# A decoder kernel walks the same instructions in another order

### What does this kernel compute?

```python
...
def _delta_rule_chunkwise(q, k, v, beta, chunk=CHUNK):
    b, h, L, dk = q.shape
    dv = v.shape[-1]
    n = L // chunk
    q = _l2norm(q)
    k = _l2norm(k)
    v = v * beta[..., None]
    kb = k * beta[..., None]
    qc, kc, vc, kbc = (t.reshape(b, h, n, chunk, -1) for t in (q, k, v, kb))
    A = jnp.einsum('bhncd,bhned->bhnce', kbc, kc)
    eye = jnp.eye(chunk, dtype=q.dtype)
    T = eye + jnp.tril(A, -1)
    inv = jax.scipy.linalg.solve_triangular(T, jnp.broadcast_to(eye, T.shape), lower=True, unit_diagonal=True)
    u = inv @ vc
    w = inv @ kbc
    strict = jnp.triu(jnp.ones((chunk, chunk), dtype=bool), 1)

    def step(S, xs):
        q_i, k_i, u_i, w_i = xs
        att = jnp.where(strict, 0.0, jnp.einsum('bhcd,bhed->bhce', q_i, k_i))
        u_adj = u_i - jnp.einsum('bhck,bhkd->bhcd', w_i, S)
        o = jnp.einsum('bhck,bhkd->bhcd', q_i, S) + att @ u_adj
        S = S + jnp.einsum('bhck,bhcd->bhkd', k_i, u_adj)
        return (S, o)
    mv = lambda t: jnp.moveaxis(t, 2, 0)
    S0 = jnp.zeros((b, h, dk, dv), dtype=q.dtype)
    S, outs = jax.lax.scan(step, S0, (mv(qc), mv(kc), mv(u), mv(w)))
    out = jnp.moveaxis(outs, 0, 2).reshape(b, h, L, dv)
    return (out, S)
...
```

### What does the change do?

Only the text `ORDER` is replaced. Both lists hold the same 1,775 steps, each once, so no engine gains or loses an instruction; the order of the steps on each engine and the dealing of the PSUM banks follow from the new list. The whole list is written anew. Shown here are the stretches with the delta rule of groups 0 and 1, and of groups 4 and 5:

```diff
--- before.py
+++ after.py
@@ -36,88 +36,95 @@
 
 
 ORDER = """
...
-f_cnt/3 f_gl/3 b_x.0/0 b_qn/1 b_tr/2 f_hid.4/3 b_k/2 f_hid.5/3 c_nb/6 c_park/6 f_gw/3 b_ks/2 b_x.1-4/0 b_gg/1 b_x.5/0
-b_v/2 b_vs/2 b_sh/2 b_x.6-7/0 b_k2/2 c_nb/7 c_park/7 b_x.8/0 f_e.0-2/3 b_ez/2 b_x.9-10/0 f_e.3/3 b_fir.3/1 b_vT/2
-b_x.11-12/0 f_e.4/3 b_x.13-16/0 f_e.5/3 f_d.0/3 b_x.17-18/0 b_q/2 b_qs/2 b_x.19-22/0 b_kk/1 b_q2/2 b_ag/1 b_sol/1
-f_d.1-2/3 b_x.23-27/0 f_d.3-5/3 f_out/3 f_na/3 b_x.28-61/0 b_xo/0 b_fir.0/2 b_x.0/1 b_fir.1-2/2 b_x.1-2/1 b_tr/3 b_v/3
-b_k/3 b_x.3/1 b_ss/2 b_vs/3 b_sh/3 b_q/3 b_ks/3 b_k2/3 b_qn/2 b_gg/2 b_x.4-8/1 b_qs/3 b_fir.3/2 b_ez/3 b_u.0/0 b_q2/3
-b_x.9-14/1 b_kk/2 b_ag/2 b_sol/2 b_x.15/1 b_p.0/0 b_ss/3 b_vT/3 b_u.1/0 b_x.16-53/1 b_p.1/0 b_fir.0-2/3 b_x.54-55/1
-b_u.2/0 b_fir.3/3 b_x.56-61/1 b_xo/1 b_x.0-4/2 b_p.2/0 b_qn/3 b_gg/3 b_x.5-6/2 b_u.0/1 b_at/0 b_p.0/1 b_x.7-11/2
-b_u.3/0 b_kk/3 b_ag/3 b_us/0 b_sol/3 b_o/0 b_x.12-13/2 b_u.1/1 b_x.14-40/2 b_p.1/1 b_oT/0 b_x.41/2 b_u.2/1 b_x.42-61/2
-b_xo/2 b_x.0-2/3 b_p.2/1 b_at/1 b_oF/0 b_u.3/1 b_us/1 b_r.0/0 b_u.0/2 b_x.3/3 b_r.1/0 b_x.4-37/3 b_p.0/2 b_x.38-39/3
-b_o/1 b_lg/0 b_u.1/2 b_x.40-52/3 b_lt/0 b_oT/1 b_p.1/2 b_x.53-61/3 b_xo/3 b_w/0 b_mx.0-3/0 b_u.2/2 b_p.2/2 b_at/2
...
-b_ez/7 b_x.2-57/5 b_u.0/4 b_p.0/4 b_x.0-2/6 b_x.58-61/5 b_xo/5 b_x.3-5/6 b_ss/7 b_fir.0-2/7 b_x.6/6 b_u.1/4 b_x.7-12/6
-b_qn/7 b_x.13-25/6 b_p.1/4 b_gg/7 b_x.26-28/6 b_fir.3/7 b_x.29-32/6 b_u.2/4 b_kk/7 b_ag/7 b_p.2/4 b_at/4 b_sol/7
-b_u.0/5 b_u.3/4 b_us/4 b_x.33/6 b_p.0/5 b_x.34-50/6 b_x.0-3/7 b_u.1/5 b_x.51-52/6 b_o/4 b_p.1/5 b_x.4-6/7 b_oT/4
-b_x.7/7 b_u.2/5 b_x.53-57/6 b_oF/4 b_x.58-61/6 b_xo/6 b_x.8-16/7 b_r.0/4 b_p.2/5 b_at/5 b_u.0/6 b_u.3/5 b_us/5
...
+f_d.0-5/2 f_mu/3 b_q2/1 b_ss/1 f_out/2 c_fa/7 b_x.0/0 f_na/2 b_fir.1-2/1 f_cnt/3 b_tr/2 b_x.1-4/0 f_gl/3 b_qn/1 c_nb/6
+b_x.5/0 b_k/2 b_x.6-8/0 b_v/2 f_hid.4-5/3 b_x.9/0 b_gg/1 b_x.10-14/0 c_park/6 b_x.15-17/0 b_vs/2 b_x.18-21/0 b_ks/2
+b_k2/2 b_fir.3/1 f_gw/3 f_e.0-2/3 b_kk/1 b_x.22-23/0 f_e.3/3 b_x.24-27/0 f_e.4/3 b_x.28/0 f_e.5/3 f_d.0-1/3
+b_x.29-34/0 b_q/2 b_qs/2 b_sh/2 b_x.35-36/0 f_d.2-3/3 b_x.37-38/0 b_q2/2 b_ez/2 f_d.4-5/3 b_fir.0/2 f_out/3 b_vT/2
+b_x.39-42/0 b_ag/1 b_sol/1 b_x.43-45/0 b_fir.1/2 b_x.46-47/0 c_nb/7 b_x.48/0 c_park/7 f_na/3 b_x.49-55/0 b_x.0/1
+b_x.56-58/0 b_fir.2/2 b_x.1-3/1 b_x.59/0 b_x.4-6/1 b_ss/2 b_x.60/0 b_x.7-8/1 b_x.61/0 b_xo/0 b_x.9-11/1 b_tr/3 b_v/3
+b_q/3 b_vs/3 b_x.12-14/1 b_qn/2 b_x.15/1 b_fir.3/2 b_sh/3 b_gg/2 b_x.16-18/1 b_qs/3 b_u.0/0 b_x.19-20/1 b_kk/2
+b_x.21-26/1 b_p.0/0 b_ez/3 b_x.27-28/1 b_ag/2 b_x.29/1 b_vT/3 b_x.30-31/1 b_u.1/0 b_x.32-37/1 a_load/6 b_x.38-41/1
+b_k/3 b_ks/3 b_p.1/0 b_q2/3 b_x.42/1 b_fir.0/3 b_x.43-47/1 b_sol/2 b_x.48-51/1 b_x.0/2 b_x.52/1 b_x.1/2 b_x.53/1
+b_x.2/2 b_x.54/1 b_x.3-4/2 b_x.55-57/1 b_x.5/2 b_x.58/1 b_k2/3 b_fir.1/3 b_x.59-60/1 b_x.6/2 b_u.2/0 b_x.7/2 b_x.61/1
+b_x.8/2 b_xo/1 b_x.9-23/2 b_ss/3 b_qn/3 b_x.24-27/2 b_fir.2-3/3 b_p.2/0 b_at/0 b_x.28/2 b_gg/3 b_x.29-39/2 b_u.0/1
+b_p.0/1 b_kk/3 b_x.40-45/2 b_u.3/0 b_u.1/1 b_us/0 b_x.46-47/2 b_p.1/1 b_o/0 b_x.48-54/2 b_ag/3 b_x.55-58/2 b_sol/3
+b_x.0/3 b_x.59/2 b_x.1/3 b_u.2/1 b_x.60/2 b_x.2-4/3 b_oT/0 b_x.61/2 b_x.5-11/3 b_p.2/1 b_xo/2 b_x.12-16/3 b_oF/0
+b_x.17-24/3 b_at/1 b_x.25-26/3 b_u.3/1 b_us/1 b_x.27-30/3 b_r.0/0 b_x.31-35/3 b_u.0/2 b_x.36-37/3 b_o/1 b_p.0/2
+b_r.1/0 b_u.1/2 b_x.38-41/3 a_load/7 b_x.42-60/3 b_lg/0 b_lt/0 b_p.1/2 b_w/0 b_mx.0/0 b_x.61/3 b_xo/3 b_u.2/2 b_oT/1
+b_mx.1-3/0 b_p.2/2 b_oF/1 b_ac/0 b_ms/0 b_at/2 b_r.0/1 b_u.3/2 b_u.0/3 y_k/0 b_us/2 b_o/2 b_on/0 b_nF/0 b_p.0/3 b_wo/0
+a_load/4 b_oT/2 b_na/0 b_r.1/1 b_u.1/3 y_tr/0 b_lg/1 b_p.1/3 y_q/0 b_u.2/3 y_sc/0 b_p.2/3 b_at/3 y_v/0 b_lt/1 y_ex/0
...
+b_x.16-17/5 b_ag/6 b_x.18-20/5 b_vT/7 b_x.21-30/5 b_sol/6 b_x.31-36/5 b_u.0/4 b_x.37-40/5 b_p.0/4 b_ks/7 b_k2/7
+b_x.41-42/5 b_q2/7 b_ss/7 b_x.0/6 b_x.43/5 b_ez/7 b_fir.0-1/7 b_u.1/4 b_x.1-3/6 b_x.44-45/5 b_x.4/6 b_x.46-47/5
+b_x.5/6 b_x.48-51/5 b_fir.2/7 b_x.6-9/6 b_x.52-59/5 b_x.10-11/6 b_p.1/4 b_x.60-61/5 b_x.12/6 b_xo/5 b_x.13-20/6
+b_fir.3/7 b_x.21-26/6 b_qn/7 b_gg/7 b_x.27-30/6 b_u.2/4 b_kk/7 b_p.2/4 b_x.31-32/6 b_at/4 b_u.0/5 b_ag/7 b_x.33-35/6
+b_u.3/4 b_us/4 b_x.36/6 b_p.0/5 b_x.37/6 b_sol/7 b_x.38-50/6 b_o/4 b_u.1/5 b_x.51-53/6 b_oT/4 b_x.54-55/6 b_p.1/5
+b_x.56-57/6 b_x.0/7 b_x.58/6 b_x.1-3/7 b_x.59/6 b_x.4-7/7 b_x.60-61/6 b_x.8-11/7 b_oF/4 b_x.12-19/7 b_u.2/5 b_xo/6
+b_x.20-27/7 b_r.0/4 b_x.28-33/7 b_p.2/5 b_at/5 b_u.0/6 b_u.3/5 b_x.34-36/7 b_p.0/6 b_x.37-44/7 b_r.1/4 b_us/5
...
```

More of the change, by code:

```diff
@@ L69 @@
[L69 to L73, removed]
@@ L99 @@
-b_ez/7 b_x.2-57/5 b_u.0/4 b_p.0/4 b_x.0-2/6 b_x.58-61/5 b_xo/5 b_x.3-5/6 b_ss/7 b_fir.0-2/7 b_x.6/6 b_u.1/4 b_x.7-12/6
-b_qn/7 b_x.13-25/6 b_p.1/4 b_gg/7 b_x.26-28/6 b_fir.3/7 b_x.29-32/6 b_u.2/4 b_kk/7 b_ag/7 b_p.2/4 b_at/4 b_sol/7
-b_u.0/5 b_u.3/4 b_us/4 b_x.33/6 b_p.0/5 b_x.34-50/6 b_x.0-3/7 b_u.1/5 b_x.51-52/6 b_o/4 b_p.1/5 b_x.4-6/7 b_oT/4
-b_x.7/7 b_u.2/5 b_x.53-57/6 b_oF/4 b_x.58-61/6 b_xo/6 b_x.8-16/7 b_r.0/4 b_p.2/5 b_at/5 b_u.0/6 b_u.3/5 b_us/5
-b_x.17-34/7 b_p.0/6 b_r.1/4 b_o/5 b_u.1/6 b_lg/4 b_x.35-44/7 b_oT/5 b_x.45/7 b_lt/4 b_p.1/6 b_x.46/7 b_oF/5
@@ L104 @@
-b_x.47-50/7 b_w/4 b_mx.0-2/4 b_u.2/6 b_x.51-61/7 b_xo/7 b_mx.3/4 b_r.0/5 b_p.2/6 b_ac/4 b_ms/4 b_at/6 b_r.1/5 b_u.3/6
-b_us/6 b_u.0/7 b_on/4 b_lg/5 b_o/6 b_p.0/7 y_v/4 b_u.1/7 b_oT/6 b_lt/5 b_nF/4 b_p.1/7 b_wo/4 b_w/5 b_mx.0/5 b_u.2/7
-b_oF/6 b_na/4 b_mx.1-3/5 b_p.2/7 b_at/7 y_tr/4 y_k/4 y_q/4 b_ac/5 b_ms/5 b_u.3/7 b_us/7 y_sc/4 y_ex/4 b_r.0-1/6 y_pT/4
-b_o/7 b_lg/6 b_on/5 b_nF/5 b_oT/7 b_lt/6 y_k/5 y_pv/4 b_oF/7 b_w/6 b_mx.0-1/6 y_na/4 b_mx.2-3/6 b_ac/6 b_ms/6 b_r.0/7
-g_tr/4 b_on/6 b_r.1/7 b_wo/5 g_h.0-1/4 g_b0/4 g_lg/4 b_nF/6 b_na/5 b_lg/7 g_d.0/4 b_wo/6 g_h.2/4 g_b1/4 g_h.3/4 g_wd/4
@@ new lines @@
+x_v/1 x_pT/0 a_c/3 x_ex/1 a_kt/7 a_err/6 x_pv/0 x_pT/1 a_s1/3 s_y x_na/0 a_na/2 s_g1 x_pv/1 a_err/7 a_dots/6 x_hF/0
+x_tr/2 x_na/1 c_q/0 x_q/2 x_hF/1 c_sc/0 c_ex/0 c_v/7 x_v/2 x_sc/2 a_out/3 s_g2 c_pT/0 x_ex/2 c_q/1 a_na/3 c_pv/0
+c_na/0 x_pT/2 a_c/6 c_sc/1 a_dots/7 x_tr/3 c_hF/0 c_w1/0 c_ex/1 a_s1/6 x_pv/2 c_ft/0 x_q/3 s_g3 x_na/2 a_c/7 c_pT/1
+x_v/3 x_sc/3 c_fa/0 a_s1/7 x_ex/3 a_out/6 x_hF/2 a_out/7 c_pv/1 c_nb/0 c_q/2 x_pT/3 f_tr/0 x_pv/3 a_na/6 a_na/7 f_lg/0
+c_sc/2 c_ex/2 x_tr/6 x_tr/7 f_lt/0 f_mu/0 c_na/1 f_hid.0-1/0 x_na/3 f_hid.2-5/0 c_hF/1 f_cnt/0 c_pT/2 x_hF/3 f_gl/0
@@ new lines @@
+c_w1/1 x_q/6 x_q/7 c_q/3 x_sc/6 x_ex/6 x_v/6 x_sc/7 c_ft/1 f_gw/0 x_v/7 c_sc/3 f_e.0-1/0 c_ex/3 c_pv/2 f_e.2-4/0
+c_fa/1 f_d.0/0 c_pT/3 c_na/2 f_d.1-3/0 x_ex/7 f_e.5/0 c_hF/2 x_pT/6 c_pv/3 c_nb/1 f_d.4-5/0 x_pT/7 a_load/2 a_load/3
+f_out/0 x_pv/6 c_na/3 f_tr/1 f_lg/1 f_lt/1 f_na/0 x_na/6 x_pv/7 f_mu/1 b_tr/0 f_hid.0-1/1 x_hF/6 c_hF/3 b_v/0
+f_hid.2/1 x_na/7 c_q/6 f_cnt/1 x_hF/7 c_w1/2 c_sc/6 f_gl/1 b_k/0 c_q/7 b_q/0 f_hid.3/1 b_ks/0 b_k2/0 c_w1/3 f_gw/1
+c_ft/2 b_qs/0 b_q2/0 f_hid.4-5/1 b_vs/0 f_e.0-3/1 c_fa/2 b_ss/0 c_ex/6 b_sh/0 b_ez/0 s_g4 f_d.0-2/1 f_e.4-5/1 c_sc/7
@@ new lines @@
+f_d.3/1 c_ft/3 c_nb/2 f_d.4-5/1 f_out/1 c_pT/6 c_ex/7 f_tr/2 c_pv/6 b_qn/0 b_gg/0 c_fa/3 c_na/6 b_vT/0 b_fir.0-1/0
+f_lg/2 b_fir.2/0 f_na/1 f_lt/2 f_mu/2 c_pT/7 c_hF/6 f_hid.0-2/2 c_nb/3 c_pv/7 b_tr/1 c_w1/6 f_tr/3 f_hid.3/2 c_na/7
+f_cnt/2 b_v/1 f_hid.0/3 b_vs/1 b_k/1 f_hid.4-5/2 c_ft/6 b_q/1 b_vT/1 b_sh/1 f_gl/2 b_qs/1 c_fa/6 c_hF/7 b_fir.3/0
+b_ez/1 f_lg/3 b_kk/0 f_lt/3 f_gw/2 f_hid.1-3/3 c_w1/7 b_fir.0/1 f_e.0-5/2 b_ag/0 b_sol/0 b_ks/1 b_k2/1 c_ft/7
+f_d.0-5/2 f_mu/3 b_q2/1 b_ss/1 f_out/2 c_fa/7 b_x.0/0 f_na/2 b_fir.1-2/1 f_cnt/3 b_tr/2 b_x.1-4/0 f_gl/3 b_qn/1 c_nb/6
@@ new lines @@
+a_load/4 b_oT/2 b_na/0 b_r.1/1 b_u.1/3 y_tr/0 b_lg/1 b_p.1/3 y_q/0 b_u.2/3 y_sc/0 b_p.2/3 b_at/3 y_v/0 b_lt/1 y_ex/0
+y_pT/0 b_oF/2 b_w/1 b_mx.0/1 a_y/4 b_mx.1-2/1 y_pv/0 a_ga/4 b_mx.3/1 b_r.0/2 y_na/0 b_r.1/2 g_tr/0 b_ac/1 b_ms/1
+b_u.3/3 b_us/3 a_km/4 b_lg/2 g_b0/0 g_lg/0 a_s0/4 a_kt/4 b_o/3 b_on/1 g_wd/0 g_h.0-2/0 y_v/1 g_b1/0 b_nF/1 b_oT/3
+a_err/4 y_k/1 a_dots/4 b_oF/3 b_lt/2 b_w/2 b_mx.0-2/2 g_d.0/0 b_wo/1 b_mx.3/2 a_load/5 b_na/1 b_ac/2 b_r.0/3 b_ms/2
+b_on/2 a_y/5 a_ga/5 g_d.1/0 b_r.1/3 a_c/4 y_tr/1 g_h.3/0 a_s0/5 y_q/1 b_lg/3 a_s1/4 g_b2/0 y_sc/1 y_ex/1 c_v/4 a_km/5
@@ new lines @@
+b_lt/3 g_d.2/0 g_b3.0-1/0 a_out/4 b_w/3 b_nF/2 g_h.4-5/0 y_pT/1 b_wo/2 b_mx.0/3 y_v/2 a_na/4 a_kt/5 g_b4/0 g_d.3/0
+g_h.6/0 b_mx.1/3 y_pv/1 y_k/2 b_na/2 x_tr/4 a_err/5 g_b5/0 b_mx.2-3/3 g_d.4/0 g_h.7/0 a_dots/5 y_na/1 x_q/4 b_ac/3
+y_tr/2 g_d.5/0 g_h.8/0 g_d.6/0 g_h.9/0 g_tr/1 x_sc/4 x_ex/4 g_d.7/0 a_c/5 y_q/2 b_ms/3 g_b0/1 g_h.0-1/1 b_on/3 x_pT/4
+x_v/4 a_s1/5 g_e1/0 y_v/3 y_sc/2 g_d.8/0 g_lg/1 g_e0/0 g_b1/1 a_out/5 y_ex/2 g_b2/1 g_b6/0 g_d.9/0 g_e3/0 g_h.2/1
+y_pT/2 x_pv/4 g_d.0-1/1 y_pv/2 a_na/5 x_tr/5 g_b3.0-1/1 x_na/4 y_k/3 x_v/5 y_na/2 g_h.3/1 c_v/5 x_q/5 x_hF/4 b_nF/3
@@ new lines @@
+g_wd/1 g_tr/2 x_sc/5 x_ex/5 c_q/4 g_h.4/1 g_d.2/1 g_h.5/1 g_b0/2 g_b4/1 x_pT/5 g_h.0-1/2 c_sc/4 c_ex/4 g_lg/2 g_b5/1
+x_pv/5 b_wo/3 g_d.3-4/1 g_wd/2 g_h.2/2 x_na/5 b_na/3 c_pT/4 g_d.5/1 g_d.0/2 g_b7/0 x_hF/5 g_h.3/2 g_d.1/2 g_h.4/2
```

(13 more changed lines are left out.)

80 lines of the change are left out of this document (27 added, 53 removed).

### What does the profiler show before the change?

The page is one execution under the profiler, slowest core; times in us unless marked ns, Lnnn a source line. Parts: engine busy times, 40 slices in busy tenths (PEclk is TensorE's granted clock), DMA queues, the critical chain, the costliest instruction groups (busy, mean ns, idle before and its releaser), DMA issues.

```text
span 1056.7 us, 21902 instructions
## 1 busy us (share of the span) xinstructions
PE 986.0 (93%) x7958; PEld 642.1 (61%) x7958; DVE 735.5 (70%) x2802; ACT 667.3 (63%) x1508; POOL 331.7 (31%) x720
## 2 busy tenths in 40 slices
PE   7989899999997989999999999999978999999996
...
DVE  2656779788978766557544688887887786857523
...
PEclk9999999999986879999999999999986999999999
...
GB/s 320 139 2 1 1 1 51 2 80 44 89 86 37 19 36 27 11 41 21 2 11 1 11 1 21 50 12 96 95 91 43 11 32 11 11 11 2 11 1 30
DMA packets 71930, 41.23 MB, mean 39 GB/s; under 512 B 52368, under 2 KB 64144, under 8 KB 71568
## 3 DMA queue, kind: packets, MB, share of 16 engines
...
...
## 4 chain that ended last, share of the span: by engine, by line
PE 48%; DVE 27%; ACT 15%; POOL 4%; issue 3%; DMA 2%; SPq 1%; POOLq 0%; ACTq 0%; DVEq 0%
PE psum L1060 6%; DVE pool L1541 5%; DVE sol_t L1546 4%; PE psum L953 4%; ACT pool L1770 4%; PE psum L521 4%; DVE pool L1490 3%; PE psum L1050 3%; PE psum L883 3%; PE psum L796 2%; PE psum L794 2%; PE psum L822 2%; PE psum L1046 2%; PE psum L1044 2%; PE psum L922 2%
## 5 line engine op out<-in xcount | busy, mean ns | idle before, releaser
L1756 ACT ACTIVATE pool<-psum 128x512 f32<-128x512 f32 x144 | 84.2, 600 | 87.9 <-PE psum L883 38.9
L1770 ACT ACTIVATE pool<-pool,small 128x128 f32<-128x128 f32 x224 | 91.7, 487 | 37.6 <-POOL small L2135 37.5
L521 PE MATMUL psum<-sb_const,pool 128*128 128x128 f32 x672 | 100.0, 283 | 12.2 <-ACT pool L1770 8.1
L2130 POOL TENSOR_SCALAR small<-small 128x4 f32<-128x4 f32 x88 | 22.4, 254 | 272.2 <-DVE small L1132 270.7
L521 PEld LDWEIGHTS psum<-sb_const,pool 128*128 128x128 f32 x672 | 78.2, 144 | 47.7 <-issue 23.4
L883 PE MATMUL psum<-pool,firw 128*32 128x512 f32 (+7 forms) x960 | 105.4, 581 | 0.0
L2133 POOL TENSOR_TENSOR small<-small,minus_half 128x4 f32<-128x4 f32 x88 | 93.3, 1061 | 7.3
L953 PE MATMUL psum<-pool,sb_l1a 128*128 128x512 f32 x192 | 92.3, 634 | 0.7 <-ACT pool L1756 0.7
L1060 PEld LDWEIGHTS psum<-sb_l1f,pool 128*128 128x128 f32 x640 | 78.2, 192 | 14.5 <-issue 12.6
L1060 PE MATMUL psum<-sb_l1f,pool 128*128 128x128 f32 x640 | 83.3, 278 | 0.0
L1363 DVE TENSOR_TENSOR pool<-pool,psum 128x512 f32<-128x512 f32 x80 | 52.6, 680 | 31.3 <-ACT pool L1895 12.9
...
## 6 DMA issues: line engine op xcount, KB each, us to landing
...
```

The costliest lines, as they stand in the source:

```text
L521: m = e.transpose(f.ap[:, part(b)], src[:, part(b)], ident)
L1756: e.activation(slot(g, i), f.ap, ACT.Copy).then_inc(f.emptied, 1)
L1770: m = e.activation(dst[:, part(b)], src[:, part(b)], ACT.Identity, bias=v["nm"][:, b:b + 1], scale=v["r"][:, b:b + 1])
```

### How fast was the old version?

| | before |
|---|---|
| median of three runs | 1063.66 us |
| lowest of them | 1056.33 us |
| span of the profiled execution | 1056.7 us |
| TensorE busy with matmuls | 986.0 us (93%) |
| VectorE busy | 735.5 us (70%) |
| ScalarE busy | 667.3 us (63%) |
| GpSimd busy | 331.7 us (31%) |

### Did it help?

Run time went down by 2.6%.

| | before | after |
|---|---|---|
| median | 1061.48 us | 1032.91 us |
| executions | 1056.33 to 1063.66 us, and one of 2446.21 us | 1029.01 to 1037.73 us |
| ratio to before, 95% interval | 1 | 0.9737 (0.97 to 0.9774) |
| span of the profiled execution | 1056.7 us | 1030.9 us |
| TensorE busy | 986.0 us | 977.8 us |

What follows compares the result with a forecast made beforehand. TensorE was taken to bound the kernel; 28 us idle plus 36 us of withheld clock gave at most 64 us, a quarter of it 16 us, so 1063.66 - 16 = 1047 us, range 1026 to 1065 us.

Steps and rivals of the forecast that it cites:

- The bound: Whole kernel: TensorE, busy 986.0 of 1056.7 us, sets the time; only its idle time and low-clock time can move.
- The mechanism forecast: Chunk ladders: a dense product between two rungs fills waits (5.3, 4.8 and 2.5 us) and keeps the clock up.
- nearly all of it from the first half: Of the 16 us gain forecast, nearly all was to come from the first half, where groups 0 to 3 change.
- small gains and losses elsewhere that cancel: Outside the three windows where the delta rule's chunks stand: small gains and losses, cancelling, so no net change.
- three windows of 100 us: 300 to 400, 700 to 800 and 800 to 900 us: 28 us idle and 36 us of clock, at most 64 us.
- almost the old one: Groups 4 to 7: TensorE's sequence from `b_u.2/4` on hardly changes, so little gain was expected there.
- The share of a quarter: A quarter of the 64 us upper bound on idle time and withheld clock was taken as the gain: 16 us.
- 36 us withheld in three windows: Low clock in the three delta-rule windows withholds 22 + 5 + 9 = 36 us, part of the 64 us bound.
- The way to the other side: Two solves share VectorE, rungs come late, idle grows 14 us: 1078 us; slower by over 2% had chance 0.07.

### Why the time was right and its parts were not

**The bound was right, or nearly so.** The forecast said that TensorE bounds the kernel and that only its idle time and its time at a low clock could move. It was busy for 986.0 of 1056.7 us and is busy for 977.8 of 1030.9 us. The kernel went from 1061.48 to 1032.91 us (ratio 0.9737). The forecast was 1047 us (its sum, 1063.66 less 16, makes 1047.7), with a range of 1026 to 1065 us that holds the time, and it had given "faster by over 2%" less of a chance (0.34) than "within 2%" (0.59). No sum of the forecast gives the lower end of its range. One thing moved that is neither idle time nor clock: in the middle of the kernel, between the delta rules of groups 0 to 3 and of groups 4 to 7, the same steps of TensorE took 4.1 us less of busy time at full clock. Its cause stays open.

**The main cause is that TensorE waits less: its idle time fell from 70.7 to 53.1 us, 17.6 of the 25.8 us between the two profiled executions.** The mechanism forecast is seen in both delta stretches. It was that a product of another group, put between two rungs of a chunk ladder, fills the wait. (A ladder is one group's chunk products, its rungs, each of which needs the ScalarE copy or VectorE subtraction of the one before.) With only the start of the list new, the stretch of groups 0 to 3 took 133.6 us, 18.0 us of it idle. With its own order new as well, at the same clock (0.82), it held five more steps of TensorE and took 134.4 us, 9.1 us of it idle. From before to after the wait for the ScalarE copy of a chunk product fell from 5.3 to 1.8 us there. In the stretch of groups 4 to 7 idle time falls from 13.4 to 4.8 us, and the waits of the chunk products for the subtraction, 5.3 us before, are gone. Whether the order of the steps does this alone, or also the PSUM banks that it deals out, no run separates.

**The step that failed is the one that shared the gain out**: "nearly all of it from the first half", with small gains and losses elsewhere that cancel. With the new list up to the end of the first delta stretch, and the old one behind it, the kernel was only 4.4 us faster (0.9958): that stretch is worth about 9.5 us, and the new start alone costs 5.1 us (1.0048). With the new list also in the middle the kernel took 1046.39 us (0.9858); the middle part, where no solve stands, is thus worth 10.6 us, and the last part, with the delta rule of groups 4 to 7 and the end, 12.8 us. The sum took its upper bound from three windows of 100 us with 28 us of idle time, and left out the 5.6 us of idle time from 400 to 700 us, in waits of about a microsecond and less. All of these went: TensorE was busy for 97.20, 98.29 and 98.87 of each 100 us, and is busy for 99.98, 100.00 and 100.00.

The forecast also called the second delta stretch almost the old one from the list of TensorE's steps. That is nearly true, yet this stretch went from 111.5 to 102.2 us. One cause is shown by the traces: a subtraction of the ladder of group 5 stood behind the beginning of the solve of group 7, which held VectorE for 1.36 us until its input was loaded, and TensorE waited 2.71 us for it; the new list begins the solve behind the subtraction, and TensorE does not wait. A product moved between two rungs (the output product of group 4) also takes a wait of 1.07 us away, but waits 0.84 us itself. With the new list up to the first rung of group 4 and the old behind it the kernel took 1046.58 us: most of the gain of the last part comes with the later rungs. TensorE's idle time fell by 6.8 us in the last part, of the 12.8 us that it is worth; what the rest is stays open.

**That the time fell into the range is in part luck.** The share of a quarter had no row behind it. The two delta stretches alone gave up 13.2 us of 27.5 us of idle time, nearly half; the start lost time where the forecast had nothing; and the middle gave about 10 us that it did not count. The total gain was 26 us in the two profiles, and 16 us had been forecast.

**The clock was over half of the sum's bound and gave little.** The forecast counted 36 us withheld in three windows and meant to get part of them back. The mean granted clock is 0.959 before and 0.957 after. The clock's two levels are 1.2 and 2.4 GHz, so 1 less the mean, times the span, is the time withheld: 43 us before, 44 us after. Over all executions its median is 43 to 48 us before (three sets of 7 to 25 executions) and 42.7 us after (four). In the delta stretch of groups 0 to 3 it did rise from before to after (0.81 to 0.87, some 8 us less withheld), in that of groups 4 to 7 it hardly moved (0.88 both times), and ahead of the first of them it fell (0.99 to 0.96, some 10 us more withheld). Seven of the kernels measured have the same list up to the end of that stretch or beyond, and its clock was anything from 0.82 to 0.87 in their profiles, so how much of the clock the list earned stays open. The Trainium skill, "TensorE: Matmul & The Clock Gate", section "HAM oscillation — how this bites in real kernels", tells of waits that keep putting the clock back down, which cost time on top of the waits; with the new list and the old walk of the solves, idle time rose by 24.9 us and the clock fell to 0.928, as that rule has it, while from before to after idle time fell by 17.6 us and the clock stayed.

**The way to the other side hardly came about.** It was that solves which share VectorE end late and hold up the ladders. In the new list the solves of groups 0 to 2 end 3.6, 2.2 and 1.8 us later than before and that of group 3 at the same time (371.5 us), and the first rung of group 0 comes 3.4 us later, but TensorE's idle time in the ladders fell. The order of the solves' steps that the new list has is needed, though: with the new list and the old walk of the solves, group 3's solve ended at 395.6 us and the kernel took 1080.71 us. And the new walk of the solves in the old list took 1065.92 us against 1059.47. The walk of the solves is a condition of the gain and not a cause by itself.

**The most visible wait was not seen to be worth its length.** The longest single wait of the second delta stretch (5.11 us, for a ScalarE copy behind three other ScalarE steps of another group) was changed alone: with the three moved out of the way, the time was 0.9902 of before beside 0.9858 without the move; the wait fell by 1.7 us, and a wait of 2.6 us came up ahead of a later chunk product. Put back ahead of the copy in the new list, they raised the wait by 1.5 us and the ratio from 0.9737 to 0.9764, which the intervals allow for two equal times.
